# Front of a token, mixer and expert kernel: coefficient products on GpSimd, sines ahead of the weights' centring, later rotations; every second filter block head by head; the last half tile in quarters

**Profile.** How to read it: one execution, slowest core, us unless ns; L and a number is a source line. 1 busy time by engine, 2 the same in 40 slices (tenths; PEclk the granted TensorE clock), 3 DMA queues, 4 the chain that set the end, 5 groups by cost and what they waited for, 6 DMA issues and landing times.

```text
span 209.5 us, 3450 instructions; the slowest of 8 cores (208.9 to 209.5 us)
## 1 busy us (share of the span) xinstructions
PE 177.7 (85%) x1110; PEld 154.1 (74%) x1110; DVE 141.3 (67%) x336; ACT 118.2 (56%) x302; POOL 122.4 (58%) x193
## 2 busy tenths in 40 slices
PE   0046598999996798889899889999999999999993
PEld 0035497998996696687678679898788888888881
DVE  0899999898994877786986836676736625824402
ACT  2999977969854479887896886561240040030000
POOL 3775999999988548557749869180590500400400
PEclk9999999999999999999999999999999999999999
DMA  3796000000000793296440000000002002002002
GB/s 86 197 308 230 2 2 3 0 0 3 0 0 3 195 244 78 58 273 189 140 135 6 0 0 5 2 0 3 0 0 100 0 3 100 0 0 100 5 0 100
DMA packets 4386, 13.46 MB, mean 64 GB/s; under 512 B 912, under 2 KB 1296, under 8 KB 4112
## 3 DMA queue, kind: packets, MB, share of 16 engines
q1 hardware_dynamic: 4368, 13.24, 21.2%
HBM read 11.14 MB, written 2.10 MB: 63 GB/s over the span
## 4 chain that ended last, share of the span: by engine, by line
PE 47%; POOL 8%; issue 5%; ACT 4%; DVE 2%; POOLq 0%; DVEq 0%; ACTq 0%
PE banks L1621 27%; PE banks L1580 6%; PE banks L1592 3%; POOL l_rstd L1045 3%; POOL wf L1050 3%; ACT squares L1374 2%; PE banks L1664 2%; PE banks L1548 2%; PE banks L1648 2%; PE banks L1558 1%; PE banks L1531 1%; POOL row L1058 1%; ACT y2l L1401 1%; PE banks L1662 1%; DVE xn L1140 1%
## 5 line engine op out<-in xcount | busy, mean ns | idle before, releaser
L1621 PE MATMUL banks<-wf,x_hi 128*128 128x512 f32 x128 | 36.4, 400 | 0.0
L740 PE MATMUL k_ps<-xs,ys 128*128 128x128 f32 (+1 forms) x256 | 31.8, 285 | 2.6 <-POOL ys L386 1.8
L740 PEld LDWEIGHTS k_ps<-xs,ys 128*128 128x128 f32 x256 | 31.1, 202 | 3.4 <-issue 3.3
L1075 POOL TENSOR_TENSOR row<-row,kT 128x1024 f32<-128x1024 f32 x4 | 9.6, 2409 | 37.7 <-DVE conv_im L1214 37.7
L1621 PEld LDWEIGHTS banks<-wf,x_hi 128*128 128x128 f32 x128 | 23.3, 189 | 5.1
L1045 POOL TENSOR_TENSOR l_rstd<-var,minus_half 128x2 f32<-128x2 f32 x18 | 12.7, 706 | 19.1 <-ACT squares L1374 19.1
L1050 POOL TENSOR_TENSOR wf<-wf_raw,wf 128x472 fp32r<-128x472 f32 x18 | 21.0, 1193 | 0.0
L1621 PE MATMUL banks<-wf,x_lo 128*128 128x512 f32 x64 | 20.8, 396 | 0.0
L1580 PE MATMUL banks<-y2l,w 128*128 128x256 f32 x64 | 16.5, 390 | 1.7 <-ACT y2l L1401 1.4
L386 POOL TENSOR_TENSOR ys<-w_im,n 128x512 f32<-128x512 f32 x16 | 17.1, 1068 | 0.4
L1374 ACT ACTIVATE squares<-banks,eps_part 128x128 f32<-128x128 f32 x36 | 13.0, 366 | 6.7 <-PE banks L1592 3.7
(11 more groups left out here) (223 smaller groups left out, 439.7 us busy)
## 6 DMA issues: line engine op xcount, KB each, us to landing
wf_raw<-in_experts SPq DMA_DIRECT2D x6, 708.0 KB, 7.6
out<-row SPq DMA_DIRECT2D x8, 256.0 KB, 2.5
w_raw<-in_experts SPq DMA_DIRECT2D x2, 708.0 KB, 5.1
row<-in_txt SPq DMA_DIRECT2D x2, 512.0 KB, 6.6
w<-in_w_t SPq DMA_DIRECT2D x1, 1024.0 KB, 9.7
w_raw<-in_w_n SPq DMA_DIRECT2D x1, 1024.0 KB, 11.7
kT<-in_row_bias SPq DMA_DIRECT2D x2, 512.0 KB, 10.4
win_sb<-in_win_n SPq DMA_DIRECT2D x1, 512.0 KB, 4.1
```

The source lines that it names most:

```text
L740: mm = pe.matmul(to, y[:, r, part, h:h + 2].rearrange("p h b c -> p (h b c)"), x[:, r, h:h + heads].rearrange("p h b a -> p (h b a)"), sta ...
L1075: pool.tensor_tensor(row[:, t], row[:, t], bias[:, 1], ALU.add).then_inc(h2_b_made, 1)
L1621: mm = pe.matmul(dst[:, half(h)], x, w, start=(start and k == 0), stop=(stop and k == 2))
```

**Old kernel.**

- time, median of 3 runs: 212.09 us (211.57 to 213.08)
- the profiled execution's own time: 211.32 us
- its span: 209.5 us
- PE, PEld busy: 177.7, 154.1 us
- DVE, ACT, POOL busy: 141.3, 118.2, 122.4 us
- granted TensorE clock, eight cores: 0.974 to 1.000

**Reference program.**

```python
def _s4d_kernel(log_dt, C, B, inv_A_real, A_imag, L):      # H = 128 tokens, N = 64 states, L = 1024; C is the input x
    dt = jnp.exp(log_dt)
    Cc = C[..., 0] + 1j * C[..., 1]
    Bc = B[..., 0] + 1j * B[..., 1]
    A = -jnp.exp(inv_A_real) + 1j * A_imag
    dtA = A * dt[:, None]
    Cc = Bc[None, :, :] * Cc
    Cc = Cc * (jnp.exp(dtA) - 1.0) / A
    V = jnp.exp(dtA[:, :, None] * jnp.arange(L))
    return 2.0 * jnp.einsum('chn,hnl->chl', Cc, V).real

def sconv(x, phazor_c, last_conv_c):
    p = jnp.tanh(jnp.abs(phazor_c)) * jnp.exp(1j * jnp.angle(phazor_c))
    prog = p[None, :] ** jnp.arange(L)[:, None]
    conv = (x convolved with prog along the sequence) + last_conv_c * prog * p
    return conv.real

def _forward(x, ...):
    h = jnp.einsum('blv,dv->bld', x, Win) + bin                   # 1024 -> 128
    for each of 4 layers:
        h = h + sconv(silu(layernorm(h, l1w, l1b)), pr + 1j * pi, lr + 1j * li) * scl
        y = layernorm(h, l2w, l2b)
        y = jax.nn.silu(jnp.einsum('bld,fd->blf', y, w1) + b1_)   # 128 -> 512
        h = h + jnp.einsum('blf,df->bld', y, w2) + b2_
    return jnp.einsum('bld,vd->blv', layernorm(h, lnl_w, lnl_b), Wout) + bout

def _L0_ffn_ref(x, gate_w, base_w, base_b, lora_A, lora_B):       # 8 experts of rank 16, top 2, on a base product 1024 -> 1024
    ...
    return (x @ base_w.T + base_b) + 2.0 * lora_out

def reference(x, txt, ...):
    h = _s4d_kernel(...)                                          # (16, 128, 1024)
    h = jnp.concatenate([h, txt], axis=1)                         # (16, 256, 1024)
    h = h + _L0_attn_ref(_layernorm(h), ...)
    h = h + _L0_ffn_ref(_layernorm(h), ...)
    return h
```

**Modification.** There are four parts.

1. The start. GpSimd now makes products of the coefficients (`coefficient_products`) that VectorE made, ahead of the first rotations; VectorE takes its reciprocal earlier. ScalarE's two passes over the input weights (`level_input_weights`, L679 and L681 before) move from ahead of the first sines to behind the text rows' moves, and TensorE's centring of these weights moves from ahead of the first block to behind it. The filling of the first banks waits for fewer moves, and four small multiplications are added ahead of the first block.
2. The rotations. The doublings of all layers' rotations up to 8, made by GpSimd before the first chunk, come behind its last one; two doublings of layer 0 go to VectorE, and the other layers' doublings come later, into the first unit of the layers. In that unit VectorE doubles layer 1 from 64 and not from 128.
3. The filter blocks. Every second block of 8 heads (`TILED`) is made head by head: `ys` of one head (64 columns) against `xs` of the same head (32 columns), written to one half of the bank's partitions, even heads to the lower and odd heads to the upper. That is 16 multiplications for a block in place of 8.
4. The end. In the last tile the second half of 512 columns is made, added and stored as two parts of 256.

```diff
--- before.py
+++ after.py
@@ -45,7 +45,12 @@
...
+
+TILED = range(1, N_BLOCK, 2)
...
@@ -119,6 +124,11 @@
...
+def parts_of(t):
+
+    return ((0, HALF), (HALF, HALF)) if t < TILES - 1 else ((0, HALF), (HALF, HALF // 2), (HALF + HALF // 2, HALF // 2))
...
@@ -297,10 +314,11 @@
...
-        bin_ps = k_bank[1][:, 0:DIM]
-        winc_bank = [k[:].rearrange("p (c d) -> p c d", c=4) for k in k_bank]
+        bin_ps = y_ps[:, 0:DIM]
+        winc_bank = [k[:].rearrange("p (c d) -> p c d", c=4) for k in (y_ps, text_ps)]
...
@@ -335,24 +353,56 @@
...
-            def mixer_tables():
+            def rates():
...
-                mul(t(0), v(PHZ_RE), v(PHZ_RE))
-                mul(t(1), v(PHZ_IM), v(PHZ_IM))
+                step(pool.tensor_tensor(t(0), v(PHZ_RE), v(PHZ_RE), ALU.mult),
+                     pool.tensor_tensor(t(1), v(PHZ_IM), v(PHZ_IM), ALU.mult))
                 step(pool.tensor_tensor(t(0), t(0), t(1), ALU.add))
                 step(pool.tensor_tensor(t(2), t(0), half[:], ALU.pow))
-                step(pool.tensor_scalar(t(1), t(0), 1e-37, None, ALU.max))
+
...
+                count_in(pool.tensor_tensor(far[:], wide(par[:, 1]), par[:, 2:4], ALU.mult))
+                pool.wait_ge(dve_small, AR_MADE)
+                count_in(pool.tensor_tensor(near[:], wide(small[:, AR]), par[:, 2:4], ALU.mult))
+                settle(0)
+                for dst, ps, op, a, b in ((0, RE, ALU.add, near[:, 0], far[:, 1]), (1, RE, ALU.subtract, near[:, 1], far[:, 0]),
+                                          (0, IM, ALU.subtract, far[:, 0], near[:, 1]), (1, IM, ALU.add, near[:, 0], far[:, 1])):
+                    count_in(pool.tensor_tensor(turned_b[ps, dst], a[ps], b[ps], op))
+                pool.wait_ge(dve_small, Q_MADE)
+                settle(0)
+                count_in(pool.tensor_tensor(near[:], turned_b[:], wide(small[:, Q]), ALU.mult))
+                assert made[0] == COEFFICIENTS
+                settle(0)
+                pool.wait_ge(c_in, 64)
+                pool.tensor_tensor(by_re[:], wider(near[:, 0]), c_in_sb[:], ALU.mult).then_inc(products_made, 1)
...
+                step(pool.tensor_scalar(t(1), t(0), 1e-37, None, ALU.max),
+                     pool.tensor_scalar(t(3), t(2), 0.0, None, ALU.is_equal),
+                     pool.memset(rot[:, 0, :, 0], 1.0), pool.memset(rot[:, 1, :, 0], 0.0))
                 step(pool.tensor_tensor(t(1), t(1), minus_half[:], ALU.pow))
-                step(pool.tensor_scalar(t(3), t(2), 0.0, None, ALU.is_equal))
-                mul(t(4), v(PHZ_RE), t(1))
+                step(pool.tensor_tensor(t(4), v(PHZ_RE), t(1), ALU.mult),
+                     pool.tensor_tensor(rot[:, 1, :, 1], v(PHZ_IM), t(1), ALU.mult))
                 step(pool.tensor_tensor(rot[:, 0, :, 1], t(4), t(3), ALU.add))
-                mul(rot[:, 1, :, 1], v(PHZ_IM), t(1))
-                step(pool.memset(rot[:, 0, :, 0], 1.0))
-                step(pool.memset(rot[:, 1, :, 0], 0.0))
-                double(pool, step, rot, rotation_products, slice(0, DEPTH), 1, EARLY)
...
@@ -416,7 +466,9 @@
...
-            mixer_tables()
+            rates()
+            coefficient_products()
+            first_turns()
...
@@ -432,10 +484,12 @@
...
-            double(pool, step, rot, rotation_products, slice(0, EARLY_LAYERS), EARLY, SEQ // 4)
+            double(pool, step, rot, rotation_products, slice(0, DEPTH), 1, EARLY)
+            pool.sem_inc(eight_turns, 1)
+            row_rstd(0, slice(0, BATCH))
             first_states()
-            row_rstd(0, slice(0, BATCH))
-            double(pool, step, rot, rotation_products, slice(EARLY_LAYERS, DEPTH), EARLY, SEQ // 8)
+            pool.wait_ge(more_turns, 1)
+            double(pool, step, rot, rotation_products, slice(0, EARLY_LAYERS), SEQ // 8, SEQ // 4)
             row_rstd(1, slice(BATCH, BATCH + 1))
...
@@ -494,7 +548,9 @@
...
-            settle(1)
+            issue(dve.reciprocal(S(Q), S(A2)))
+            assert count[0] == Q_MADE
+            settle(2)
             turns_of(0)
             dve.wait_ge(act_small, 3)
             dve.wait_ge(grown, 1)
@@ -503,27 +559,17 @@
             dve.tensor_scalar(whole_turns, turns[:], ROUND, None, ALU.add).then_inc(rounded, 1)
             dve.tensor_scalar(center[:], ident[:], -1.0 / DIM, None, ALU.add).then_inc(center_made, 1)
             part_of_turn(0)
-            issue(dve.reciprocal(S(Q), S(A2)))
-
-            wide = lambda k: k.unsqueeze(1).to_broadcast([P, 2, TOK])
             wider = lambda k: k.unsqueeze(1).unsqueeze(3).to_broadcast([P, 2, TOK, BATCH])
-            a_c, w_r, w_i = second_ps[:, 0:2], second_ps[:, 2], second_ps[:, 3]
-            issue(dve.tensor_tensor(a_c, wide(S(AR)), c_ab, ALU.mult))
-            issue(dve.tensor_tensor(pair[:], wide(p_im), c_ab, ALU.mult))
+            by_im = first_ps
+            dve.wait_ge(coefficients, COEFFICIENTS)
+            dve.wait_ge(c_in, 64)
+            issue(dve.tensor_tensor(by_im, wider(near[:, 1]), c_in_sb[:], ALU.mult))
             settle(0)
-            issue(dve.tensor_tensor(S(PAR2), a_c[:, 0], pair[:, 1], ALU.add))
-            issue(dve.tensor_tensor(S(AR2), a_c[:, 1], pair[:, 0], ALU.subtract))
+            dve.wait_ge(products_made, 1)
+            hs_ps = level_ps[:, 512:1024].rearrange("p (k h b) -> p k h b", k=2, b=BATCH)
+            issue(dve.tensor_tensor(hs_ps[:, 0], by_re[:, 0], by_im[:, 1], ALU.subtract))
+            issue(dve.tensor_tensor(hs_ps[:, 1], by_re[:, 1], by_im[:, 0], ALU.add))
             settle(0)
...
@@ -604,6 +650,18 @@
...
+            dve.wait_ge(eight_turns, 1)
+            for l in range(EARLY_LAYERS):
+                double_one(dve, step, rot, rotation_products, l, EARLY, SEQ // 8)
+            dve.sem_inc(more_turns, 1)
             row_stats(BATCH)
             row_eps(slice(BATCH, BATCH + 1))
...
@@ -671,14 +729,21 @@
...
+            def level_input_weights():
+                act.wait_ge(win_in, 32)
...
+            def move_input_weights():
+                for k, bank in enumerate(winc_bank):
...
-            act.wait_ge(win_in, 32)
-            act.activation(winc[:].rearrange("p c d -> p (c d)"), win[:], ACT.Copy, scale=-1.0 / VOC, accum_out=win_mean[:]).then_inc(win_counted, 1)
-            act.wait_ge(win_counted, 1)
-            act.activation(win[:], win[:], ACT.Identity, bias=win_mean[:]).then_inc(win_centered, 1)
...
@@ -687,14 +752,11 @@
...
             sines(0)
-            for k, bank in enumerate(winc_bank):
-                act.wait_ge(winc_done, k + 1)
-                act.activation(winc[:, 4 * k:4 * k + 4], bank, ACT.Copy).then_inc(winc_made, 1)
...
             round_turns(1)
-            move_bin()
+            level_input_weights()
...
@@ -703,6 +765,10 @@
...
                     sines(q + 1)
+                    if q == 0:
+                        move_input_weights()
+                    if q == 2:
+                        move_bin()
...
@@ -727,13 +793,17 @@
...
-                    if g == 0:
-                        pe.wait_ge(xT_moved, 2 * BATCH)
-                    if g == 1:
-                        pe.wait_ge(bin_made, 1)
+                    if g < 2:
+                        pe.wait_ge(xT_moved, BATCH + 1 + g)
                     if g >= 2:
                         pe.wait_ge(k_moved, MOVES * (g - 1))
-                for h in range(0, H_BLOCK, 2):
+                for h in range(H_BLOCK if n in TILED else 0):
+                    side = h % 2
+                    to = k_bank[g % 2][side * NB:(side + 1) * NB, (first + h) * BATCH * NA:(first + h + 1) * BATCH * NA]
+                    for part in range(2):
+                        mm = pe.matmul(to, y[:, r, part, h].rearrange("p b c -> p (b c)"), x[:, r, h].rearrange("p b a -> p (b a)"),
+                                       start=(part == 0), stop=(part == 1))
+                for h in range(0, 0 if n in TILED else H_BLOCK, 2):
                     heads = min(4, H_BLOCK - h)
                     to = k_bank[g % 2][:, (first + h) * BATCH * NA:(first + h + heads) * BATCH * NA]
                     for part in range(2):
...
@@ -765,29 +836,30 @@
...
-                pe.wait_ge(xT_moved, 2 * BATCH)
+                pe.wait_ge(winc_made, 1)
...
                 pe.wait_ge(text_in[b], 16)
-                if k >= 2:
-                    pe.wait_ge(winc_made, k - 1)
                 for c in range(4):
                     mm = pe.transpose(text_bank[k][:, c], row[:, 2 * b + 1, (4 * part + c) * P:(4 * part + c + 1) * P], ident[:])
                 mm.then_inc(text_turned, 1)
 
             pe.wait_ge(consts, CONSTS)
-            for k in range(2):
+            for k in range(2 * BATCH):
                 turn_text(k)
-            center_weights()
-            for k in range(2, 2 * BATCH):
-                turn_text(k)
-            center_bin()
+            pe.wait_ge(xT_moved, BATCH)
+            for _ in range(4):
+                pe.matmul(y_ps[:, 0:P], ident[:], ident[:], start=True, stop=True)
```

(93 more changed lines are left out.)

36 lines of the change are left out of this document (21 added, 15 removed).

**Predicted.** The front was taken as serial at its start and bound by TensorE at its end. 1.4 + 1.9 - 0.7 + 0.3 = 2.9 us, from 212.09 to about 209.1 us, range 206.3 to 212.6 us.

**Outcome.** The kernel now needs 1.0% less time.

The kernel after the change takes 209.47 us (209.37 to 209.57, 4 runs) against 211.84 us before in the same measurement: ratio 0.9897, 95% interval 0.9877 to 0.9918, 1.0% faster. The slowest core's span went from 209.5 to 207.6 us.

What follows compares the result with a forecast made beforehand.

Steps and rivals of the forecast that it cites:

- The sines begin about 2.2 us earlier.: Start of the front: ScalarE's two passes over the input weights, moved behind, let the sines begin about 2.2 us earlier.
- The passes come back ahead of the second chunk's sines, so that 1.4 us are carried on.: Second chunk: the same 2.2 us of passes stand ahead of its sines, so about 1.4 us is carried on.
- A block head by head takes 1.2 us instead of 1.84 and saves 1.9 us at the end of the front.: End of the front, TensorE: 1.2 us instead of 1.84 for three of six blocks saves about 1.9 us.
- VectorE's small doublings and the later rotations give 0.7 us back.: Layer 0 and first unit: VectorE's two small doublings and the later rotations cost about 0.7 us.
- The end gains 0.3 us.: End of the kernel: last addition from 0.75 to about 0.4 us, narrower multiplications taking back little; 0.3 us gained.
- The strongest rival: TensorE's filter blocks: 0.115 us an instruction whatever size, 3.7 us a block, time about 218 us; slower by over 1% 0.14.

**Why the prediction was right, and which step was wrong.**

The forecast was 209.1 us with a range of 206.3 to 212.6 (212.09 less the sum of 2.9 is 209.19, so 209.2); measured were 209.47 us against 211.84 before, a ratio of 0.9897 (0.9877 to 0.9918). The forecast ratio, 0.986, lies outside that interval: the gain is 1.0% and not 1.4%, and whether it is over 1% is not settled.

**The main cause of the gain is that ScalarE's two passes over the input weights no longer stand ahead of the first sines, which start 2.4 us earlier, and that TensorE, with every second filter block made head by head (a thin block), is fast enough not to hold this back: the earlier start and the thin blocks gain only together.** With the two passes put back ahead of the sines, all else changed, the kernel took 211.5 and 211.8 us. With old blocks only, all else changed, it took 211.19 us. With thin blocks only it took 212.8 to 213.1 us. The kernel before took 211.67 us beside these three. Only all together gave 209.47. No run undid by themselves GpSimd's coefficient products, the later rotations, the place of the centring, the four small multiplications or the quarters at the end.

The number came near in part by luck. In the mean of the eight cores the last operand of the filter blocks comes 1.9 us earlier (1.4 forecast), TensorE's lag behind it is 2.2 us shorter (1.9 forecast), 1.3 us are lost again before the layers (0.7 forecast), the clock, which the sum did not have, takes 0.3 us, and the end gains 0.4 (0.3 forecast). That adds up to the 2.9 us by which the mean of the spans fell. But the time is that of the slowest core, and its span fell by 1.9 us. Errors of both signs cancelled.

1. *The sines begin about 2.2 us earlier.* Right: 14.68 instead of 17.08 us in the mean of the cores, as ScalarE's passes of 1.07 and 1.15 us left its path. With the passes alone put back they began at 17.04 us.
2. *The passes come back ahead of the second chunk's sines, so that 1.4 us are carried on.* The reason was wrong, the size near. The passes fit into ScalarE's wait for VectorE: on the slowest core they end at 25.16 us, the next turns at 25.01, and VectorE's tables of the second chunk of 32 heads start 2.2 us earlier in the mean. What took 0.3 us away afterwards is TensorE, which on that core centres the weights from 27.58 to 30.3 us ahead of its second block: ScalarE's moves wait for it and stand ahead of the next sines. It falls on the cores that are still at the lower clock then (first half of the centring 1.59 to 1.87 us instead of 1.11 to 1.19), whose layers begin at 66.38 to 66.71 us, the others' at 65.44 to 65.77. The tables of chunk 3 and the last operand start 1.9 us earlier in the mean.
3. *A block head by head takes 1.2 us instead of 1.84 and saves 1.9 us at the end of the front.* The price was right: 1.15 us for 32 instructions, 34 ns for each (1.08 us from its start to the next block's), where an old block of 16 takes 1.97 us. TensorE's lag behind the last operand fell from 4.83 to 2.66 us, 2.2 us. **What the sum took for granted, and what is wrong, is that this saving and the earlier start are worth something each by itself.** With old blocks only, the start's gain of 2.0 us at the tables of chunk 2 is 0.2 us at those of chunk 3, where TensorE has the centring and old blocks to do in between. With thin blocks only, the statistics of the token rows start about 2.5 us earlier where the clock holds, but the layers only about 0.8 us earlier, because the power for the rows (GpSimd's `rstd`, which scales them) stands behind GpSimd's doublings; VectorE was seen to wait 1.94 us for it. And the slowest core does not get these 0.8 us: on most cores the clock falls in the second chunk, or at the longer pause ahead of the layers. So the thin blocks are worth 2.5 us at the start of the layers in the changed kernel (66.06 against 68.57 us without them), 1.5 of them by not holding up the chunks and only 1.0 at the end of the front, where the forecast had them all; in the old kernel they gain nothing.
4. *VectorE's small doublings and the later rotations give 0.7 us back.* Too small. From TensorE's last filter block, 4.0 us earlier, to the start of the layers, 2.75 us earlier, 1.3 us are lost. VectorE's doublings are ahead of the statistics, and GpSimd's doubling of layer 0 from 32 to 64, which waits for them, is ahead of the power: with VectorE's doublings left out the statistics came 1.1 us earlier but the layers only 0.26 us (the kernel took 208.56 us). Both chains have to become shorter to gain more there. The rotations moved into the first unit cost nothing that shows: from the first to the second `hc` product (TensorE's multiplication of the layers' rows by the identity) the cores at full clock need 4.14 to 4.16 us, as before.
5. *A term that the sum did not have: the clock.* TensorE, done earlier, idles about 2.4 us ahead of the layers on six of eight cores instead of 1.1, and on three of these the granted clock falls to the lower level; they need 0.7 to 0.9 us more in the first unit. The slowest core of the profiled execution is one of them. Filling the pause with small multiplications took the fall away on every core, but the kernel's time moved too little to measure (208.96 to 209.86 us), so its price in the final time is not settled.
6. *The end gains 0.3 us.* Right in size: 0.39 us, 0.27 from the shorter last addition and 0.19 from its end to the span's end, less 0.05 for TensorE's narrower multiplications (8.74 against 8.69 us) and 0.02 by which the addition follows them later.

Between the profiled executions this adds up, slowest core against slowest core: the layers start 2.44 us earlier (69.15 to 66.71); the second `hc` product only 1.54 us, 0.9 having gone to the clock; the last tile 1.51 us; the end of the span 1.90 us.

The strongest rival, that an instruction's price does not fall with its size (a thin block would take 3.7 us), fell at the first row of a thin block, 1.15 us. The Trainium skill's page TensorEngine Tiling (Array Packing), section Key Properties, says that different tiles of the array can load weights and multiply in parallel; the even and odd heads write different halves of the partitions, and the 34 ns for an instruction agree with it, but no run here separates that overlap from the mere smallness of the operands.

**What to carry to other kernels.**

Where three engines take turns, a term of the sum is worth something only if the next engine in the ring is not late itself: ask of each saving separately what would stop it if it came alone, and price the parts by undoing one at a time from the whole, not only by adding one at a time to the old. When an engine off the path is given work "in its idle time", look at the queue behind it: here the centring stands among TensorE's filter blocks, and without cheaper blocks the start's 2.0 us at the second chunk were 0.2 us at the third. A faster TensorE makes longer pauses, so look for the granted clock at each new pause, on every core and not on the profiled one alone. And where the time is that of the slowest core, compare the cores too: here the mean gained 2.9 us and the slowest 1.9.

**What the hardware showed that was not expected.**

Ahead of the layers TensorE lost its clock on part of the cores after pauses of 2.2 to 2.8 us, and on none after shorter ones, of up to 1.7 us. The table has TensorE's pause ahead of the layers, and the cores of the profiled execution that then needed 4.76 to 5.05 us from the first to the second `hc` product instead of 4.14 to 4.16.

| kernel | pause, us | cores that lost the clock |
|---|---|---|
| before | 1.1 | 0 of 8 |
| the whole change | 1.5 to 2.4 | 3 of 8 |
| with old blocks only | 1.1 | 0 of 8 |
| before, with thin blocks | 2.7 | 3 of 8 |
| the same, an earlier pause filled | 2.6 to 2.8 | 4 of 4 |
| with the passes ahead of the sines | 2.3 to 2.4 | 6 of 8 |
| without VectorE's doublings | 1.1 to 2.4 | 2 of 8 |
| with this pause filled | 0.7 to 1.1 | 0 of 8 |

In the third chunk of the whole change cores 3 and 7 lost it too, after pauses of 2.03 and 1.87 us, and cores 2 and 6 kept it after 1.74 and 1.79. Cores with the same pause in the same execution differ, and no run here shows what decides between them.

The printed clock and the durations can disagree. In the run with old blocks only, seven of eight cores show a granted clock of 1.00 throughout, and yet their first filter block takes as long (3.53 to 3.65 us) as on the one that shows 0.50 there (3.61 us). The slowest core:

```profile
20.00:24.00 4.00, 2.08 (x8) 1.78 (x8) 3.45 (x5) 2.48 (x5) 3.92 (x5) 1.00 0.02 8
24.00:28.00 4.00, 3.20 (x15) 3.23 (x16) 3.84 (x7) 3.94 (x7) 3.92 (x7) 1.00 0.01 2
```

The columns are length, busy times of PE, PEld, DVE, ACT, POOL, granted clock, DMA share and GB/s. The first block of this core starts in the second stretch and takes 3.64 us; at full clock such a block takes 1.97 us. The traces of these seven cores hold no record of the clock before 27.6 to 29.7 us, and a stretch without a record is printed as 1.00. The 1.000 among the eight cores of the kernel before is of that kind as well: its first record is at 30.2 us. The Trainium skill's page TensorE: Matmul & The Clock Gate, section Seeing it yourself, warns that these events have been seen to be unreliable, and this trace agrees. So no conclusion here rests on a core's mean granted clock alone; a known block's duration decides.

A thin block at the lower clock took 1.94 instead of 1.15 us, 1.7 times as long, an old one 3.64 instead of 1.97 us, 1.85 times: the thin one stays the cheaper of the two.
